# Window attention with negated scores and minima, q normalised on GpSimd, the output product in split single passes, and a new order of steps

**Profile.** The page is one execution under the profiler, slowest core; times in us unless marked ns, Lnnn a source line. Parts: engine busy times, 40 slices in busy tenths (PEclk is TensorE's granted clock), DMA queues, the critical chain, the costliest instruction groups (busy, mean ns, idle before and its releaser), DMA issues. The chain is left out here.

```text
span 5050.0 us, 100310 instructions
## 1 busy us (share of the span) xinstructions
PE 4361.4 (86%) x32256; PEld 2832.9 (56%) x32256; DVE 3809.5 (75%) x9274; ACT 2686.9 (53%) x5074; POOL 1232.7 (24%) x1285
## 2 busy tenths in 40 slices
PE   5888797888897499989989999997788889888887
PEld 4777686777674233333333333333577767677676
DVE  6888556888558688979878788894788855788855
ACT  5666334666333066757656566774466633566522
POOL 4454104445015100000000000003445400454400
PEclk9999899999999689989989898999899989999999
DMA  2001100001105322020220202001000110000012
GB/s 75 18 17 34 32 15 22 19 17 32 35 28 155 75 25 27 2 27 2 27 27 2 27 2 27 2 2 62 30 19 17 32 35 16 21 19 17 30 38 76
DMA packets 178541, 149.61 MB, mean 30 GB/s; under 512 B 22320, under 2 KB 173456, under 8 KB 176528
## 3 DMA queue, kind: packets, MB, share of 16 engines
q1 hardware_dynamic: 136144, 120.78, 10.3%
q10 hardware_dynamic: 42112, 25.17, 1.7%
HBM read 82.45 MB, written 29.88 MB: 22 GB/s over the span
## 5 line engine op out<-in xcount | busy, mean ns | idle before, releaser
L1223 ACT ACTIVATE d_probs<-d_st 128x1024 f32<-128x1024 f32 (+3 forms) x1152 | 1088.9, 956 | 584.5 <-PE d_st L1154 311.0
L1261 DVE TENSOR_REDUCE d_chunk_max<-d_s 128x1 f32<-128x512 f32 x1792 | 1150.8, 686 | 168.3 <-PE d_s L1123 146.7
L315 ACT ACTIVATE probs_s<-scores_s,nbias_s,rnorm_s 128x256 f32<-128x256 f32 x1024 | 601.0, 589 | 434.7 <-DVE nbias_s L357 434.5
L1178 PE MATMUL d_o<-d_probs,d_v 128*32 128x256 f32 (+1 forms) x8704 | 734.2, 404 | 4.7 <-ACT d_sums L1217 1.8
L1123 PE MATMUL d_s<-d_k,d_q 48*128 48x512 f32 (+3 forms) x2304 | 596.5, 514 | 143.9 <-DVE d_chunk_max L1261 67.0
L1123 PEld LDWEIGHTS d_s<-d_k,d_q 48*128 48x128 f32 x2304 | 230.1, 196 | 659.6 <-DVE d_chunk_max L1261 466.8
L351 DVE CUSTOM_DVE_ANT_0 scores_s<-ring_s,masks 128x256 f32<-128x256 f32 x1024 | 371.6, 417 | 264.3 <-PE ring_s L247 264.3
L1154 PE MATMUL d_st<-d_q,d_k 50*128 50x512 f32 (+3 forms) x2304 | 469.8, 403 | 17.9 <-issue 17.5
L233 PE MATMUL ring_s<-ident,probs_s 128*128 128x128 f32 x2048 | 263.7, 280 | 194.5 <-DVE tokens L393 181.0
L1304 POOL CAST d_max_parts<-d_neg_max 128x8 fp32r<-128x8 f32 x64 | 12.1, 189 | 1616.5 <-DVE d_neg_max L1266 1567.0
L425 POOL TENSOR_TENSOR rnorm_s<-ssq_s,minus_half 128x16 f32<-128x16 f32 x128 | 374.4, 2925 | 26.2 <-POOL ssq_s L421 25.6
(11 more groups left out here) (144 smaller groups left out, 8600.5 us busy)
## 6 DMA issues: line engine op xcount, KB each, us to landing
rope_raw_s<-in_rope_dram SPq DMA_DIRECT2D x128, 128.0 KB, 3.4
parts_dram<-c_partsT ACTq DMA_DIRECT2D x32, 512.0 KB, 3.7
d_q<-parts_dram SPq DMA_DIRECT2D x42, 256.0 KB, 11.5
d_k<-parts_dram SPq DMA_DIRECT2D x42, 256.0 KB, 16.5
h_s<-tokens SPq DMA_DIRECT2D x128, 64.0 KB
mlp_h_s<-tokens SPq DMA_DIRECT2D x32, 256.0 KB
h_s<-tokens SPq DMA_DIRECT2D x128, 63.5 KB
mlp_h_s<-tokens SPq DMA_DIRECT2D x32, 254.0 KB
```

The source lines that it names most:

```text
L315: nc.scalar.activation(probs[:, cur.slot, head], scores[:, head], ACT.Exp, bias=nbias[:, cur.slot, head:head + 1], scale=rnorm[:, cur.slot ...
L1178: mm = nc.tensor.matmul(o_ps[32 * c:32 * c + 32, cols], vh[:, b, head, j0 + odd], probs[:, n % PROBS, head, cols], start=(j0 == 0 and half ...
L1223: nc.scalar.activation(probs[:, n % PROBS, :, col:GW], st[:, n % 2, :, col:GW], ACT.Exp).then_inc(exp_made, 1)
L1261: nc.vector.tensor_reduce(largest, s, AX.X, ALU.max).then_inc(s_read, 1)
```

**Timings so far.**

| what | value |
| --- | --- |
| median of 3 runs | 5019.95 us (5010.09 to 5020.31) |
| time of the profiled execution | 5051.81 us |
| its span | 5050.0 us |
| granted TensorE clock, mean | 0.94 |
| TensorE busy | 4361.4 us (86%) |
| VectorE busy | 3809.5 us (75%) |
| ScalarE busy | 2686.9 us (53%) |
| GpSimd busy | 1232.7 us (24%) |

**Reference program.**

```python
def _layer(x, wqkv, qs, ksc, wo, ...):
    h = shift_token(x)
    q, k, v = split_heads(h @ wqkv)
    q = l2norm(q) * qs
    k = l2norm(k) * ksc
    q, k = rotary_xpos(q, k)      # t * cos * scale + rotate_half(t) * sin * scale
    o = local_attention(q, k, v)  # below
    x = x + o @ wo
    ...

def local_attention(q, k, v):
    ...
    sim = einsum('bhwid,bhwjd->bhwij', bq * 8.0, bk)   # 128 queries x 256 keys a window
    sim = where((i < j) | (i > j + WINDOW) | (j == -1), -max, sim)
    attn = softmax(sim)
    return einsum('bhwij,bhwjd->bhwid', attn, bv)
```

**Patch.** The masks hold +1e30 in place of -1e30, and the two q rows of the rotary table are negated, so the scores come out negated and VectorE takes minima. q is multiplied by its reciprocal norm on GpSimd together with k, in one instruction over both; the exponential's scale is the constant -1 and its bias is the minimum itself, and the two instructions that made the bias are gone. The probabilities have one buffer in place of two. The sums are split in a high part (copied by ScalarE in the midst of its exponentials) and a low part (VectorE), wo is split once in each layer, and the output product becomes three single-pass products of those parts. On TensorE the tokens of the tile two ahead are turned before q and k, and on ScalarE they are copied first; VectorE copies v before it takes the sums, adds the output product to the stream between the first rotary product and the two crossed ones, and reduces the squares one step later; GpSimd joins q and k first and makes the reciprocal norms after. In the causal attention one constant is negated when it is copied, since the masks' sign changed.

```diff
-        probs = sb("probs", [P, 2, WH, 2 * P])
+        lowest = sb("lowest", [P, 2, WH])
+        probs = sb("probs", [P, WH, 2 * P])
-        oT = sb("oT", [P, INNER // P, P])
+        oT = [sb("oT" + n, [P, INNER // P, P], F32R) for n in ("_high", "_low")]
+        wo = [sb("wo" + n, [P, INNER // P, D], F32R) for n in ("_high", "_low")]
...
         @block.tensor  # step: hT of nxt2 is turned ahead of q and k of cur
...
-                    for j in range(INNER // P):
-                        mm = nc.tensor.matmul(ring[:, OUT, 0:D], oT[:, j], m.wo[:, j], start=(j == 0), stop=(j == INNER // P - 1))
+                    if not is_prv2:
+                        pe.wait_ge(sem.wo_split, layers + 1)
+                    for n, (parts, j) in enumerate((parts, j) for parts in SPLIT_PRODUCTS for j in range(INNER // P)):
+                        mm = nc.tensor.matmul(ring[:, OUT, 0:D], oT[parts[0]][:, j], wo[parts[1]][:, j],
+                                              start=(n == 0), stop=(n == len(SPLIT_PRODUCTS) * INNER // P - 1))
...
         @block.scalar
+            def high_sums(prv):
+                act.wait_ge(sem.o_summed, prv.count + 1)
+                nc.scalar.copy(oT[0][:], o_ps[:]).then_inc(sem.oT_high_made, 1)
...
                     for head in range(WH):
-                        if head % 4 == 0:
-                            act.wait_ge(sem.nbias_made, 2 * cur.count + head // 4 + 1)
-                        nc.scalar.activation(probs[:, cur.slot, head], scores[:, head], ACT.Exp,
-                                             bias=nbias[:, cur.slot, head:head + 1], scale=rnorm[:, cur.slot, head:head + 1],
+                        if head == 4 and is_prv:
+                            high_sums(prv)
+                        act.wait_ge(sem.masked, WH * cur.count + head + 1)
+                        nc.scalar.activation(probs[:, head], scores[:, head], ACT.Exp,
+                                             bias=lowest[:, cur.slot, head:head + 1], scale=-1.0,
...
         @block.vector
+                if is_nxt:
+                    dve.wait_ge(sem.squared, 2 * nxt.count + 2)
+                    nc.vector.tensor_reduce(ssq[:, nxt.slot], squares[:]...).then_inc(sem.ssq_made, 1)
                 if is_cur:
...
-                                                       scale=1.0, scalar=-3e38, op0=ALU.add, op1=ALU.max,
-                                                       accum_out=smax[:, cur.slot, head:head + 1]).then_inc(sem.masked, 1)
-                        if head % 4 == 3:
-                            k = 4 * (head // 4)
-                            dve.wait_ge(sem.masked, WH * cur.count + head + 1)
-                            nc.vector.scalar_tensor_tensor(out=nbias[:, cur.slot, k:k + 4], in0=smax[:, cur.slot, k:k + 4], scalar=-1.0,
-                                                           in1=rnorm[:, cur.slot, k:k + 4], op0=ALU.mult, op1=ALU.mult).then_inc(sem.nbias_made, 1)
+                                                       scale=1.0, scalar=3e38, op0=ALU.add, op1=ALU.min,
+                                                       accum_out=lowest[:, cur.slot, head:head + 1]).then_inc(sem.masked, 1)
+                if is_cur:
+                    dve.wait_ge(sem.v_made, cur.count + 1)
+                    if is_prv:
+                        dve.wait_ge(sem.o_summed, prv.count + 1)
+                    nc.vector.tensor_copy(v[:, cur.slot], qkv_ps[:, 2]).then_inc(sem.v_copied, 1)
                 if is_prv:
-                    dve.wait_ge(sem.o_summed, prv.count + 1)
-                    nc.vector.tensor_copy(oT[:], o_ps[:]).then_inc(sem.oT_copied, 1)
+                    dve.wait_ge(sem.oT_high_made, prv.count + 1)
+                    nc.vector.tensor_tensor(oT[1][:], o_ps[:], oT[0][:].bitcast(F32), ALU.subtract).then_inc(sem.oT_copied, 1)
...
                     if is_nxt:
-                        dve.wait_ge(sem.qk_rotated, nxt.count + 1)
+                        dve.wait_ge(sem.qk_joined, nxt.count + 1)
                     nc.vector.tensor_tensor(turned[:]...)
+                if is_prv:
+                    dve.wait_ge(sem.out_made, prv.count + 1)
+                    nc.vector.tensor_tensor(X[:, prv.place], X[:, prv.place], ring[:, OUT, 0:D], ALU.add).then_inc(sem.x_added, 1)
+                if is_nxt2:
...
                     nc.vector.tensor_tensor(cr[:, :, :, H:WD], ...).then_inc(sem.qk_read, 1)
-                if is_prv:
-                    dve.wait_ge(sem.out_made, prv.count + 1)
-                    nc.vector.tensor_tensor(X[:, prv.place], ...).then_inc(sem.x_added, 1)
-                if is_nxt2:
-                    nc.vector.tensor_reduce(ssq[:, nxt2.slot], squares[:]...).then_inc(sem.ssq_made, 1)
...
         @block.gpsimd
+                pass_gate(pool, sem, sem.qk_read, cur.count + 1)
+                if exists(pair, odd, -1):
+                    pool.wait_ge(sem.qkT_made, 2 * last.count + 2)
+                nc.gpsimd.tensor_tensor(qk[:, 1], turned[:, 1], crossed[:, 1], ALU.add)
+                nc.gpsimd.tensor_tensor(qk[:, 0], turned[:, 0], crossed[:, 0], ALU.add).then_inc(sem.qk_joined, 1)
                 pass_gate(pool, sem, sem.ssq_made, cur.count + 1)
...
-                nc.gpsimd.tensor_tensor(qk[:, 1]..., turned[:, 1]..., rnorm[:, cur.slot, WH:2 * WH]..., ALU.mult).then_inc(sem.qk_rotated, 1)
+                nc.gpsimd.tensor_tensor(qk[:]..., qk[:]..., rnorm[:, cur.slot]..., ALU.mult).then_inc(sem.qk_rotated, 1)
```

More of the change, by code:

```diff
@@ L39 @@
 GW = GT * P
-NEG = -1e30
+NEG, FAR = -1e30, 1e30
 EPS = 1e-5
@@ L139, in window_attention @@
         scores = sb("scores", [P, WH, 2 * P])
-        smax = sb("smax", [P, 2, WH])
-        nbias = sb("nbias", [P, 2, WH])
-        probs = sb("probs", [P, 2, WH, 2 * P])
+        lowest = sb("lowest", [P, 2, WH])
+        probs = sb("probs", [P, WH, 2 * P])
         psum_row = sb("psum_row", [P, 2, WH])
@@ L202, in step @@
                 is_prv2 = exists(pair, odd, -2)
-                if is_cur:
-                    pe.wait_ge(sem.qk_rotated, cur.count + 1)
-                    for c, slot in ((0, QT), (1, KT)):
-                        if is_prv:
[L208 to L211, removed]
                 if is_nxt2:
@@ L220, in step @@
                     mm.then_inc(sem.hT_made, 1)
+                if is_cur:
+                    pe.wait_ge(sem.qk_rotated, cur.count + 1)
+                    for c, slot in ((0, QT), (1, KT)):
+                        if is_prv:
+                            pe.wait_ge(sem.masked, WH * prv.count + 4 + 3 * c)
+                        for j in range(WH // 2):
+                            mm = nc.tensor.transpose(ring[:, slot, j * P:(j + 1) * P], qk[:, c, j * P:(j + 1) * P], m.ident[:])
+                        mm.then_inc(sem.qkT_made, 1)
                 if is_prv:
@@ L233, in step @@
                                 mm = nc.tensor.transpose(ring[:, PT[n], (2 * i + b) * P:(2 * i + b + 1) * P],
-                                                         probs[:, prv.slot, 2 * n + i, b * P:(b + 1) * P], m.ident[:])
+                                                         probs[:, 2 * n + i, b * P:(b + 1) * P], m.ident[:])
                         mm.then_inc(sem.pT_made, 1)
@@ L298, in step @@
                         nc.scalar.copy(m.w2_parts[0][:, chunks], m.w2[:, chunks]).then_inc(sem.w2_high_made, 1)
+                if is_nxt2:
+                    act.wait_ge(sem.hT_made, nxt2.count + 1)
+                    nc.scalar.copy(hT[0][:, nxt2.slot], ring[:, HT, 0:D].rearrange("p (c t) -> p c t", t=P)).then_inc(sem.hT_copied, 1)
                 if is_cur:
@@ L303, in step @@
                     nc.scalar.copy(kT[:, :, cur.slot], ring[:, KT].rearrange("p (j t) -> p j t", t=P)).then_inc(sem.qkT_copied, 1)
-                if is_nxt2:
-                    act.wait_ge(sem.hT_made, nxt2.count + 1)
-                    nc.scalar.copy(hT[0][:, nxt2.slot], ring[:, HT, 0:D].rearrange("p (c t) -> p c t", t=P)).then_inc(sem.hT_copied, 1)
                 if is_prv:
@@ L312, in step @@
                     for head in range(WH):
-                        if head % 4 == 0:
-                            act.wait_ge(sem.nbias_made, 2 * cur.count + head // 4 + 1)
-                        nc.scalar.activation(probs[:, cur.slot, head], scores[:, head], ACT.Exp,
-                                             bias=nbias[:, cur.slot, head:head + 1], scale=rnorm[:, cur.slot, head:head + 1],
+                        if head == 4 and is_prv:
[3 more added lines that the diff above has]
+                                             bias=lowest[:, cur.slot, head:head + 1], scale=-1.0,
                                              accum_out=psum_row[:, cur.slot, head:head + 1]).then_inc(sem.probs_made, 1)
+                if is_prv and not is_cur:
+                    high_sums(prv)
                 if is_nxt2:
@@ L324, in _ @@
             act.wait_ge(sem.w_attn_in, m.w_attn_count(before))
```

(49 more changed lines are left out.)

3 lines of the change are left out of this document (2 added, 1 removed).

**Predicted.** A loop closed by the addition to the stream bound the kernel; shortened to 12.3 us, it leaves TensorE's order binding at 13.3 us a tile. 5020 - 186 (1.5 us over 124 steps) + 10 (wo) = 4844 us, between 4790 and 4925.

**Outcome.** The edit saved 4.1% of the run time.

The changed kernel takes 4814.2 us, median of 4 runs (4805.15 to 4827.11), beside 5017.28 us of the kernel before. The ratio is 0.9591, 95% interval 0.9568 to 0.9614: faster by 203 us. The profiled execution has a span of 4825.3 us.

The account below looks back on a forecast made before the run.

Parts of the forecast that it names:

- what the prediction put first: Window attention: two bias instructions, 0.94 us each, leave the loop, so exponentials begin some 2 us earlier.
- The loop: Window attention, 14.8 us a tile: turn probabilities, scores, masked maxima, exponentials, normalise, rotate, add to the stream.
- The bias off the loop: Window attention: removing two bias instructions of 0.94 us lets exponentials start behind the first mask, some 2 us earlier.
- its own way to the other side: VectorE: two GpSimd holds of 0.94 us a tile land on normalising; kernel near 5035 us; chance of slower 0.05.
- The sum of the loop, 12.3 us: Window attention: bias and crossed products leave, a 0.7 us ScalarE copy joins; the loop falls about 2.5 us to 12.3.
- the prediction's bad case: Window attention: GpSimd holds on VectorE's normalising give back the 1.5 us a tile; kernel near 5035 us; chance of slower 0.05.
- TensorE's order binds at 13.3 us: TensorE, window attention: 12.8 us of work plus 0.5 us of waits, above all on copies of turned q and k.
- The split output product: TensorE: the output product goes from 2.0 us to twelve single passes, 1.6 us, saving 0.4 us a tile.
- The copy of the sums: ScalarE, window attention: one copy added to the loop, about 0.7 us a tile.
- The crossed products behind the addition: VectorE, window attention: two products of 0.68 us less an overlap leave the loop, now behind the addition to the stream.
- Splitting wo, 10 us: Once in each of four layers: splitting wo costs about 2.5 us, 10 us in all.

**Why the prediction was right in its time and wrong in part of its reasons.**

The measured time, 4814.2 us, is 30 us from the predicted 4844 and within 4790 to 4925 us. A tile of the window attention fell from 14.84 to 13.36 us, as forecast (13.3). The main cause of the gain is the new order of the steps, and not what the prediction put first. With the order alone (the bias instructions and maxima kept, only k multiplied on GpSimd, the old output product) a tile took 12.88 us and the kernel 4766.71 us, ratio 0.9494 (0.9458 to 0.953), a larger gain than that of the full change. TensorE was then busy for 60.00 of 60 us, where it is busy for 53.64 in the kernel before. With minima and the multiply over q and k alone, in the kernel before, a tile took 14.47 us and the kernel 4957.63 us. Put on top of the new order, with the old output product in both, the same two cost 0.46 us a tile (12.88 to 13.34).

**The loop.** The prediction took a loop through VectorE as what bound the kernel before, closed by the addition to the stream, for which TensorE waited 1.55 us a tile. That VectorE's step held TensorE back was right. That the addition closed the loop was not: with the addition alone moved ahead of the crossed products TensorE waited 0.4 us for it in place of 1.6, and the tile kept its 14.84 us. In the kernel after, what binds is a loop that the prediction did not have, from VectorE's crossed products through GpSimd's joins, norms and multiply back to VectorE's normalising; the 0.55 us for which TensorE waits for the addition are its mark. With the multiply cut to 8 elements, which leaves q and k unnormalised, that wait is gone and a tile takes 12.59 us.

**The bias off the loop.** The prediction took the two bias instructions at 0.94 us each as work that leaves, though its own way to the other side supposed that GpSimd held them. They were waiting and not work. In the kernel before (timeline, start us, us):

```profile
402.63 1.27 POOL L426 TENSOR_TENSOR turned_s<-turned_s,crossed_s 128x512 f32<-128x512 f32 x1
...
402.83 1.08 DVE L357 SCALAR_TENSOR_TENSOR nbias_s<-smax_s,rnorm_s 128x4 f32<-128x4 f32 x1
...
405.10 1.05 POOL L432 TENSOR_TENSOR qk_s<-turned_s,rnorm_s 128x512 f32<-128x512 f32 x1
...
405.33 0.85 DVE L357 SCALAR_TENSOR_TENSOR nbias_s<-smax_s,rnorm_s 128x4 f32<-128x4 f32 x1
```

Each ends as the GpSimd instruction beside it ends (403.91 beside 403.90, 406.18 beside 406.15). With GpSimd's joins moved ahead and the bias kept they took 0.16 us. So the exponentials did start 2 us earlier, as predicted, but most of what the bias cost goes also when the joins move and the bias stays.

**The sum of the loop, 12.3 us.** This is the step that failed: the loop measured 13.36 us. The sum left out what the multiply of double width does to the normalising. The prediction had named such a hold, as its way to the other side, and valued it at two times 0.94 us a tile. It was real and of about that size: the first four normalising instructions took 2.91 us in place of 1.14. With the multiply cut to 8 elements they took 1.14 us again and a tile 12.59 us. Of the 1.8 us of the hold 0.77 us show in the tile, since behind that the loop is shorter than TensorE's own order. Taken off in full, the hold would leave a loop of about 11.6 us (an estimate, 13.36 less 1.77). That is why the hold didn't take the whole gain back: the prediction's bad case laid it on top of 13.3 us, and it lengthens only the loop.

**TensorE's order binds at 13.3 us.** The prediction took TensorE's work as 12.8 us a tile and added 0.5 us for waits on the copies of q and k, so that its order bound. It doesn't bind. The busy time is as predicted (57.35 of 60 us, 12.8 us a tile), but TensorE can go through its order in 12.59 us, as it does with the small multiply, busy for 60.00 of 60 us. The waits on the copies don't exist; the only wait of TensorE that the trace shows is that for the addition, 0.55 us a tile. Two errors of opposite sign so met: a loop taken 1.0 us too short, and an order taken 0.7 us too long. That the time of a tile came out at 13.3 us is luck.

**The split output product.** Counted at 0.4 us a tile less for TensorE; measured 0.29 (1.89 to 1.60 us), and worth nothing here, since TensorE waits: with the old product put back the kernel took 4805.54 us and a tile 13.34 us. Where TensorE is full it counts: 12.88 us a tile with the order alone and the old product, 12.59 us with the split product and the small multiply. The copy of the sums that it needs on ScalarE, taken as 0.7 us without a row, took 0.59 us.

**The crossed products behind the addition.** Credited with 1.2 us. Alone in the kernel before, this move gave nothing (5009.32 us, ratio 0.9988, 0.9962 to 1.0014): TensorE's wait went over to the low part of the tokens, 1.1 us a tile, which stood behind the reduction of the squares. A chain from that reduction through GpSimd to the second bias instruction and back also closes in the time of one tile there. The change moves the reduction behind the low part and GpSimd's joins ahead of its norms, and so acts on both. So it is several moves together that give the gain of the order; which of them are needed was not tried.

**Splitting wo, 10 us.** That figure came from no row, and it was too high. The split stands ahead of the first split of tokens (first layer of the kernel after; start us, us):

```profile
31.36 1.04 ACT L335 CAST wo_high_s<-wo 128x1024 fp32r<-128x1024 f32 x1
...
32.43 1.23 DVE L406 TENSOR_TENSOR wo_low_s<-wo,wo_high_s 128x1024 fp32r<-128x1024 f32 x1 [10.33 <-ACT wo_high_s L335]
```

From the first copy of weights to the first split of tokens a layer took 5.7, 5.1, 5.5 and 5.7 us before and takes 6.2, 6.8, 6.2 and 6.5 us after, some 4 us more for the four.

**The 30 us.** The four layers fell by 204 us, while 1.48 us in 124 steps make 184. The other 20 us lie mostly in the stretch from the first split to the first addition of each layer, which the prediction took as unchanged. Those 20 us and some 6 of the 10 us for wo are most of the 30 us by which the forecast was too high; the rest is less than the runs of one kernel differ by (4805.15 to 4827.11 us).

**What to carry to other kernels.**

Before an instruction of a few elements is counted at its measured length, look for the GpSimd instruction that ends when it ends; the cure may be to move that one and not to remove the small one. When work is moved to GpSimd to relieve another engine, ask which VectorE instructions it will run beside: here the minima with the wider multiply cost 0.46 us a tile, and the new order alone had earned 1.96. One reordered instruction may show nothing by itself, because the next reuse of the same buffers waits in its place; the waits of the profile, read after each move, name the next one.

**What the runs showed of the hardware.**

- The length of a VectorE instruction that runs beside GpSimd depends on which GpSimd instruction it is. Four normalising instructions (128x256, SBUF to SBUF) took 1.14 us beside none, 1.73 us beside the last part of a 1.04 us multiply and the 0.78 us scaling of the rotary tables, and 2.91 us beside a 1.91 us multiply and that scaling (0.79 us). But a two-input instruction of four elements took 0.16 us in the midst of GpSimd's 2.93 us power of 128x16, and in the kernel before 1.08 us beside its addition of 128x512. The Trainium skill, "SBUF — State Buffer", section "Who interferes with whom", has the holder keep the shared ports for its whole instruction; the additions and multiplies agree, and the power does not, at least for its output of 16 elements a partition.
- An exponential over 128x256 with a bias operand takes 499 ns with an immediate scale and 590 ns with a scale from a tile. The Trainium skill, "ScalarE: Activation LUTs", section "What ACT_TABLE_LOAD costs", gives about 93 ns for each such operand; the 90 ns agree.
